# Per-token factors replicated over the partitions by four transposes of a column read with stride zero, in place of ones times a diagonal matrix

## Chip, core and metric

The kernel runs on one core of one Trainium2 chip. The metric is the device time of one execution in microseconds (us). Shown are the median of three runs and, for the reading of where time goes, one execution taken by the hardware profiler. Engines: PE is TensorE (PEld its weight loads), DVE VectorE, ACT ScalarE, POOL GpSimd, SP the engine that issues the transfers.

## What is computed

Two layers run over x of 8 sequences, 512 tokens and 512 features, all in float32. Each starts from a norm over the features whose factor belongs to a token. The second also quantises its hidden activations per token:

```
x = x + a_alpha * attention(gamma * rmsnorm(x) + beta)       # 16 heads
x = x + f_alpha * (silu(n @ gate.T) * (n @ hidden.T) @ out.T + out_b),  n = gamma * rmsnorm(x) + beta
h = x * (scale * rsqrt(mean(x * x) + EPS))
val, gate = split(h @ up_w.T);  h = val * gelu(gate)
s = 127.0 / clip(max(abs(h), axis=-1), 1e-05, None)          # one per token
hq = clip(round(h * s), -128.0, 127.0) / s
x = hq @ wq.T + x                                            # wq is ternary times its mean
```

## The kernel before, in words

Activations lie with features on the 128 partitions and the 512 tokens of a sequence along the free dimension. A sequence is a tile, so there are 8 tiles, and three stages: A (attention), B (the gated layer), C (the quantised layer). Each stage runs all 8 tiles before the next begins. In C the quantisation and the down product of tile t-1 run beside the up products of tile t, so C has nine tile slots, the last of which holds only the tail of tile 7. Every engine runs a program written by hand in a fixed order and waits on semaphores.

A per-token factor comes out of a reduction with tokens on the partitions: 4 columns of 128 values each, `[128, 4]`. It is needed along the free dimension, the same on every partition, `[128, 512]`. Going from the one to the other is called a spread here. Before, a spread had two steps. An elementwise operation multiplied the identity (read four times over) by the column values (each read 128 times over), which gave a `[128, 4, 128]` diagonal matrix in SBUF. One f32 matmul with a `ones` matrix as the stationary operand then summed over the partitions, which puts value q of column c in column 128c+q of every partition.

There are two users of it.

- **The norm.** `norm_sum` (L250, PE) sums the squares per token, `norm_start` (L257 to L264, DVE) makes a first guess of the reciprocal root, `norm_newton` (L274 to L280, POOL) refines it in 12 small operations and then builds the diagonal `rdiag` (L282). `norm_rows` (L287, PE) is the matmul, and `norm_copy` (L292, ACT) takes the bank to SBUF. It runs 24 times, once for each tile of each stage and one tile ahead of its use: ahead of the first tile, in slot 11 of 64 in A, behind step 11 of 16 in B, and ahead of step 12 in C. In A the PE's next scores and transposes wait for `norm_copy`, since the bank is the one that attention transposes use.
- **The quantisation.** `scales` (L998 to L1008, DVE) takes the maximum per token, makes `ascale` (its reciprocal) and `afac`, and builds two diagonals, `diag[0]` (L1006, with the factor 127) and `diag[1]` (L1008). In step 2 of the C tile, PE spreads both, L904 into C_BANK and L907 into N_BANK. DVE then scales and rounds from C_BANK (`quantise`, L981 and L988), ACT copies N_BANK to `fac` (L948), and ahead of step 3's weights ACT and DVE split the next up weights (L705, L709). PE's next value product waits for DVE's product of step 2 (L968). It runs 8 times, the last in the slot that has no up products.

The attention transposes (L427) already use the form that the change brings in: `pe.transpose` of a `[128, 128]` block of `P`, with the block as the stationary operand and the identity as the moving one.

The three waits that matter read:

```
pe.wait_ge(s_rd, T + 1)              # norm_rows: POOL's rdiag
pe.wait_ge(s_sc, 6 * (t - 1) + 5)    # L904: DVE's diag[0]
pe.wait_ge(s_sc, 6 * (t - 1) + 6)    # L907: DVE's diag[1]
```

Of the kernel before, what the change touches and what calls it, by code (L numbers as in the profile page):

```python
# [22 lines left out]
KT = D // 128  # L23
# [37 lines left out]
def build(nc, x, wA, wB, wC, wD, modw, cond, outb, out):  # L61
    F, R, BF, I = mybir.dt.float32, mybir.dt.float32r, mybir.dt.bfloat16, mybir.dt.int32
    ALU, ACT, AX = mybir.AluOpType, mybir.ActivationFunctionType, mybir.AxisListType
# [3 lines left out]
    with ctx:  # L67
        base = (nc.sbuf_base + 63) // 64 * 64

        def place(name, shape, dt, at):  # L70

            return nc.alloc_sbuf_tensor_at(name, shape, dt, offset=base + at)

        def sem(name):
            return ctx.enter_context(nc.semaphore(name))

        KB = 1024
        W, H, X, SM = 0, 96 * KB, 144 * KB, 209664

        ident = place("ident", [128, 128], F, SM)  # L80
        ones = place("ones", [128, 128], F, SM + 512)
# [7 lines left out]
        ascale = place("ascale", [128, 2, KT], F, SM + 2656)  # L89
        afac = place("afac", [128, KT], F, SM + 2688)  # L90
# [5 lines left out]
        xr = place("xr", [128, KT, L], F, 136 * KB)  # L96
        sq = place("sq", [128, L], F, X + 40 * KB)
        ss = place("ss", [128, L], F, X + 42 * KB)
        rdiag = place("rdiag", [128, KT, 128], F, X + 44 * KB)

        wq = place("wq", [128, 2, 3, KT, D], R, W)
        QK = place("QK", [96, 2, 2, 4, L], R, W + 48 * KB)
# [28 lines left out]
        mx = place("mx", [128, 2, L], F, W + 92 * KB)  # L131
        wdq = place("wdq", [128, JT, D], BF, X + 16 * KB)
        q = place("q", [128, 4, L], BF, X + 36 * KB)
        diag = [place(f"diag{i}", [128, KT, 128], F, X + at * KB) for i, at in enumerate((46, 40))]
        rawD = place("rawD", [128, 2, D], F, X + 56 * KB)
        fac = place("fac", [128, L], F, X + 58 * KB)

# [19 lines left out]
        s_nps = sem("s_nps")  # L157
        s_rc = sem("s_rc")
        s_nt = sem("s_nt")
        s_rd = sem("s_rd")  # L160
        s_hu = sem("s_hu")
        s_nb = sem("s_nb")
        s_nr = sem("s_nr")
# [51 lines left out]
        s_D = sem("s_D")  # L215

        SCALE = (NH / D) ** 0.5
        EYE = ident[:, :].rearrange("p (o q) -> p o q", o=1).to_broadcast([128, KT, 128])

        def spread(v):  # L220

            return v.rearrange("p (c o) -> p c o", o=1).to_broadcast([128, KT, 128])

        def mod(b, which, kt):

# [40 lines left out]
        def norm_newton(pool, T):  # L266

            c, r, half = nrm[:, 1], nrm[:, 2], nrm[:, 3]
            pool.wait_ge(s_rc, 4 * T + 4)
            for i in range(3):  # L270
                n = 12 * T + 4 * i
                if i:
                    pool.wait_ge(s_nt, n)
                pool.tensor_tensor(c, r, r, ALU.mult).then_inc(s_nt, 1)  # L274
                pool.wait_ge(s_nt, n + 1)
                pool.tensor_tensor(c, c, half, ALU.mult).then_inc(s_nt, 1)
                pool.wait_ge(s_nt, n + 2)
                pool.tensor_tensor(c, c, three_halves[:, :], ALU.add).then_inc(s_nt, 1)
                pool.wait_ge(s_nt, n + 3)
                pool.tensor_tensor(r, r, c, ALU.mult).then_inc(s_nt, 1)  # L280
            pool.wait_ge(s_nt, 12 * T + 12)
            pool.tensor_tensor(rdiag[:, :, :], EYE, spread(r), ALU.mult).then_inc(s_rd, 1)  # L282

        def norm_rows(pe, T, at):

            pe.wait_ge(s_rd, T + 1)
            pe.matmul(bank[at][:, :], ones[:, :], rdiag[:, :, :].rearrange("p c q -> p (c q)"),  # L287
                      start=True, stop=True).then_inc(s_nb, 1)

        def norm_copy(act_, T, at):  # L290
            act_.wait_ge(s_nb, T + 1)
# [587 lines left out]
        def pe_C(pe, t, par, prev=True, cur=True, norm=True):  # L879
            T, s = 2 * B + t, JT * (B + t)  # L880
            if cur:
                h_ready(pe, T)
                gate_up(pe, s, 0, par)
                if not prev:
                    pe.wait_ge(s_ab, B)
                    pe.matmul(bank[C_BANK][:, 0:B], ones[:, :], wsum[:, :], start=True,
                              stop=True).then_inc(s_wm, 1)
            if prev:
                pe.wait_ge(s_am, JT * t)
                for c in range(4):  # L890
                    mm = pe.transpose(bank[N_BANK][:, 128 * c:128 * c + 128],
                                      mx[:, 1 - par, 128 * c:128 * c + 128], ident[:, :])
                mm.then_inc(s_mt, 1)
            if cur:
                value_up(pe, s, 0, par)
                gate_up(pe, s + 1, 1, par)
                value_up(pe, s + 1, 1, par)

            def step(j, r, first=False):
                if cur:  # L900
                    gate_up(pe, s + j, r % 2, par)
                if prev and first:
                    pe.wait_ge(s_sc, 6 * (t - 1) + 5)
                    pe.matmul(bank[C_BANK][:, :], ones[:, :], diag[0][:, :, :].rearrange("p c q -> p (c q)"),  # L904
                              start=True, stop=True).then_inc(s_bs, 1)
                    pe.wait_ge(s_sc, 6 * (t - 1) + 6)
                    pe.matmul(bank[N_BANK][:, :], ones[:, :], diag[1][:, :, :].rearrange("p c q -> p (c q)"),  # L907
                              start=True, stop=True).then_inc(s_bf, 1)
                if cur:
                    value_up(pe, s + j, r % 2, par)  # L910
                if prev:
                    down(pe, t - 1, j - 2, (r - 2) % 4, first=first)

            step(2, 2, first=True)
            with pe.Fori(0, 2) as i:
                for r in range(4):
                    step(4 * i + (3 + r), 3 + r)
            for j in range(11, JT):
                if norm:
                    if prev and j == 11:  # L920
                        pe.wait_ge(s_fc, t)
                    norm_pe(pe, T + 1, j - 1)
                step(j, j)
            if prev:
                down(pe, t - 1, JT - 2, 2)
                down(pe, t - 1, JT - 1, 3, last=True)
# [31 lines left out]
        def dve_C(dve, t, par, prev=True, cur=True, norm=True):  # L958
# [34 lines left out]

            def scales():

                n = 6 * (t - 1)
                dve.wait_ge(s_mt, t)
                dve.reduce_max(amax[:, 0], bank[N_BANK][:, :].rearrange("p (c f) -> p c f", c=KT),  # L998
                               AX.X).then_inc(s_sc, 1)
                dve.wait_ge(s_sc, n + 1)  # L1000
                dve.tensor_scalar(amax[:, 1], amax[:, 0], 1e-5, None, ALU.max).then_inc(s_sc, 1)
                dve.wait_ge(s_sc, n + 2)
                dve.reciprocal(ascale[:, 0], amax[:, 1]).then_inc(s_sc, 1)
                dve.tensor_scalar(afac[:, :], amax[:, 1], wmean[:, 3:4], None, ALU.mult).then_inc(s_sc, 1)
                dve.wait_ge(s_sc, n + 4)
                dve.scalar_tensor_tensor(out=diag[0][:, :, :], in0=EYE, scalar=127.0, in1=spread(ascale[:, 0]),  # L1006
                                         op0=ALU.mult, op1=ALU.mult).then_inc(s_sc, 1)
                dve.tensor_tensor(diag[1][:, :, :], EYE, spread(afac[:, :]), ALU.mult).then_inc(s_sc, 1)  # L1008

            def output():  # L1010

# [356 lines left out]
```

## Time and profile before

| what | value |
|---|---|
| median of 3 runs | 2935.82 us (2931.84 to 2938.13) |
| the profiled execution's own time | 2935.13 us |
| its span in the profile | 2933.3 us |
| PE busy | 2834.0 us, 97% of the span |
| DVE, ACT, POOL busy | 57%, 47%, 19% |
| mean granted clock of PE | 0.988 |
| stages in the span | A to 955 us, B to 2031 us, C to the end |

The profile is of one execution, so its durations add up to its own 2935.13 us and not to the median. Matmuls are pipelined: a record of 590 ns for one matmul includes its fill and drain, and what it costs in a stream is read from the distance between starts. The granted clock is 1.00 at 2.4 GHz and 0.50 at 1.2 GHz. Where the program issues one f32 matmul of 512 columns, the trace has two instructions.

### The profile page before, as it was taken

How to read it: one execution, taken by the hardware profiler on the slowest of the kernel's cores; microseconds unless marked ns; L12 is line 12 of the kernel's file. 1: busy time of each engine (PE TensorE's matmuls, PEld its weight loads, DVE VectorE, ACT ScalarE, POOL GpSimd, SP SyncE). 2: the span in 40 equal slices, each digit the busy share in tenths (PEclk: the TensorE clock that was granted, in tenths of full speed). 3: DMA queues.
4: the chain of work that ended last, by engine and by line, in shares of the span. 5: the costliest groups of instructions: out<-in, count | busy, mean ns of one | idle time of the engine just before them, and what ended most of it. 6: DMA issues, size and time to landing. Idle time of an engine off the chain costs nothing.

```text
span 2933.3 us, 44908 instructions
## 1 busy us (share of the span) xinstructions
PE 2834.0 (97%) x14776; PEld 2216.6 (76%) x14826; DVE 1676.7 (57%) x2486; ACT 1378.6 (47%) x2592; POOL 561.1 (19%) x666
## 2 busy tenths in 40 slices
PE   7999999999999999999999999999999999999997
PEld 5777777777776888887888788888777777777774
DVE  4855756757568444535453435444666566566566
ACT  4865856758668343434343343334333333333331
POOL 2211211211112030303021211203113113113100
PEclk9999999999999999999999999999999999999999
DMA  5323323324234300101010101031101011011001
GB/s 169 81 73 100 86 75 82 88 73 97 72 93 144 122 15 36 38 13 50 0 50 0 50 0 50 15 129 61 43 33 43 1 43 43 0 43 43 0 29 44
DMA packets 51770, 163.22 MB, mean 56 GB/s; under 512 B 8608, under 2 KB 8608, under 8 KB 41888
## 3 DMA queue, kind: packets, MB, share of 16 engines
q1 hardware_dynamic: 51616, 161.26, 17.9%
q8 instruction: 86, 1.41, 0.2%
q14 instruction: 68, 0.56, 0.1%
HBM read 85.73 MB, written 25.17 MB: 38 GB/s over the span
## 4 chain that ended last, share of the span: by engine, by line
PE 77%; issue 13%; DVE 5%; POOL 3%; ACT 1%; DMA 0%; DVEq 0%; POOLq 0%; ACTq 0%; SPq 0%
PE bank L715 33%; PE bank L741 12%; PE bank L427 7%; PE bank L349 5%; PE bank L404 5%; PE bank L458 4%; PE bank L364 3%; PE bank L508 3%; PE bank L875 2%; DVE xr L844 1%; POOL ss L244 1%; PE bank L287 1%; DVE ytmp L841 1%; PE bank L250 1%; POOL sq L236 1%
## 5 line engine op out<-in xcount | busy, mean ns | idle before, releaser
L715 PE MATMUL bank<-h,up 128*128 128x512 f32 x6144 | 1474.1, 396 | 28.8 <-DVE hid L968 14.8
L715 PEld LDWEIGHTS bank<-h,up 128*128 128x128 f32 x6144 | 1153.4, 188 | 297.2 <-DVE hid L968 18.8
L420 ACT ACTIVATE P<-bank,negmax 128x512 f32<-128x512 f32 x512 | 352.5, 690 | 159.7 <-DVE negmax L409 155.3
L409 DVE TENSOR_REDUCE negmax<-bank 128x1 f32<-128x512 f32 x512 | 350.5, 686 | 124.4 <-PE bank L404 120.8
L732 ACT ACTIVATE act<-bank 128x512 f32<-128x512 f32 x256 | 152.5, 596 | 479.9 <-PE bank L715 462.2
L741 PE MATMUL bank<-hidden,dn 128*128 128x512 f32 x1536 | 367.7, 389 | 0.0
L771 DVE TENSOR_TENSOR prod<-bank,act 128x512 f32<-128x512 f32 x128 | 88.5, 691 | 457.3 <-PE bank L715 457.3
L427 PE MATMUL bank<-ident,P 128*128 128x128 f32 x2048 | 317.0, 278 | 22.0 <-ACT PT L439 19.9
L741 PEld LDWEIGHTS bank<-hidden,dn 128*128 128x128 f32 x1536 | 288.3, 188 | 59.9
L427 PEld LDWEIGHTS bank<-ident,P 128*128 128x128 f32 x2048 | 260.2, 143 | 79.7 <-ACT PT L439 20.9
L274 POOL TENSOR_TENSOR nrm<-nrm 128x4 f32<-128x4 f32 x72 | 29.9, 415 | 1471.4 <-DVE nrm L264 1467.6
L941 ACT ACTIVATE act<-hid 128x512 f32 (+1 forms) x128 | 80.9, 632 | 402.3 <-DVE hid L968 402.3
L404 PE MATMUL bank<-QK 96*128 96x512 f32 x512 | 231.5, 453 | 0.2 <-ACT P L420 0.2
L763 ACT ACTIVATE hidden<-prod 128x512 fp32r<-128x512 f32 x128 | 80.9, 632 | 306.3 <-DVE prod L771 306.3
L349 PE MATMUL bank<-h,wq 128*128 128x512 f32 x720 | 224.3, 423 | 0.0
L709 DVE TENSOR_TENSOR up<-rawB,up 128x1024 fp32r<-128x1024 f32 x128 | 167.4, 1308 | 94.9 <-ACT up L705 94.9
L968 DVE TENSOR_TENSOR hid<-bank,act 128x512 f32<-128x512 f32 (+1 forms) x128 | 88.1, 688 | 224.8 <-PE bank L715 194.4
L709 DVE TENSOR_TENSOR up<-rawC,up 128x1024 fp32r<-128x1024 f32 x128 | 167.6, 1309 | 71.1 <-ACT up L705 65.5
L441 DVE COPY PT<-bank 128x512 f32<-128x512 f32 x256 | 174.5, 682 | 7.0 <-PE bank L427 7.0
L439 ACT ACTIVATE PT<-bank 128x512 f32<-128x512 f32 x256 | 152.6, 596 | 40.7 <-issue 24.3
L309 POOL TENSOR_TENSOR h<-xn,h 128x512 fp32r<-128x512 f32 x92 | 119.0, 1294 | 267.0 <-ACT h L305 264.8
L296 POOL TENSOR_TENSOR xn<-xn,ss 128x512 f32<-128x512 f32 x92 | 133.6, 1483 | 189.4 <-ACT ss L292 189.4
(108 smaller groups left out, 2862.3 us busy)
## 6 DMA issues: line engine op xcount, KB each, us to landing
QK<-stage SPq DMA_DIRECT2D x384, 128.0 KB, 2.3
xn<-x SPq DMA_DIRECT2D x24, 1024.0 KB, 4.8
xr<-x SPq DMA_DIRECT2D x24, 1024.0 KB, 4.8
x<-xr SPq DMA_DIRECT2D x16, 1024.0 KB, 4.1
rawB<-wB SPq DMA_DIRECT2D x16, 768.0 KB, 6.1
rawC<-wC SPq DMA_DIRECT2D x16, 512.0 KB, 3.3
out<-xr SPq DMA_DIRECT2D x7, 1024.0 KB, 3.9
rawD<-wD SPq DMA_DIRECT2D x8, 512.0 KB, 5.9
```

Source lines behind the costliest of these rows:

```text
L296: dve.tensor_tensor(xn[:, kt], xn[:, kt], ss[:, :], ALU.mult).then_inc(s_xm, 1)
L349: mm = pe.matmul(bank[PJ_BANK[i]][:, :], wq[:, a, which, kt, 128 * FEATS[g]:128 * FEATS[g] + 128], h[:, 0, c, kt], start=(k == 0), stop=(k ...
L404: pe.matmul(bank[S_BANK[n % 3]][:, :], QK[:, g % 2, 0, hh, 128 * qt:128 * qt + 128], QK[:, g % 2, 1, hh], start=True, stop=True).then_inc( ...
L409: dve.reduce_max(negmax[:, n:n + 1], bank[S_BANK[n % 3]][:, :], AX.X, negate=True).then_inc(s_nm, 1)
L420: act_.activation(P[:, n % 4], bank[S_BANK[n % 3]][:, :], ACT.Exp, bias=negmax[:, n:n + 1], accum_out=sums[:, n // UN % 2, c:c + 1]).then_ ...
L427: mm = pe.transpose(bank[T_BANK[n % 2]][:, 128 * kt:128 * kt + 128], P[:, n % 4, 128 * kt:128 * kt + 128], ident[:, :])
L439: eng.activation(to, src, ACT.Copy).then_inc(s_evA, 1)
L441: eng.tensor_copy(to, src).then_inc(s_evV, 1)
L709: dve.tensor_tensor(up[:, p, 1], raw[:, j, 0:2 * D], up[:, p, 0], ALU.subtract).then_inc(s_ul, 1)
L715: mm = pe.matmul(bank[to][:, :], up[:, p, a, D * half + 128 * kt:D * half + 128 * kt + 128], h[:, par, c, kt], start=(k == 0), stop=(k == 11))
L732: act_.activation(act[:, p], bank[G_BANK][:, :], func).then_inc(s_act, 1)
L741: mm = pe.matmul(bank[Y_BANK[m]][:, :], dn[:, p, a, 128 * m:128 * m + 128], hidden[:, p, c], start=(first and k == 0), stop=(last and k == 2))
```

## The change

The diagonals, the operations that build them and their semaphore are gone. A new helper, `replicate`, writes each 128 columns of the bank with one transpose whose stationary operand is a single column of the factors, read 128 times over with stride zero. `norm_rows` waits for the 12th small operation of POOL instead of for the diagonal. In `scales` a small `[128, 4]` operation multiplies by 127. PE waits once, for the last of the five small DVE operations, and then issues the eight transposes of both spreads.

```
+        def replicate(pe, at, v):
+            for c in range(KT):
+                mm = pe.transpose(bank[at][:, 128 * c:128 * c + 128], v[:, c:c + 1].to_broadcast([128, 128]),
+                                  ident[:, :])
+            return mm
...
-            pool.wait_ge(s_nt, 12 * T + 12)
-            pool.tensor_tensor(rdiag[:, :, :], EYE, spread(r), ALU.mult).then_inc(s_rd, 1)
...
-            pe.wait_ge(s_rd, T + 1)
-            pe.matmul(bank[at][:, :], ones[:, :], rdiag[:, :, :].rearrange("p c q -> p (c q)"),
-                      start=True, stop=True).then_inc(s_nb, 1)
+            pe.wait_ge(s_nt, 12 * T + 12)
+            replicate(pe, at, nrm[:, 2]).then_inc(s_nb, 1)
...
-                    pe.wait_ge(s_sc, 6 * (t - 1) + 5)
-                    pe.matmul(bank[C_BANK][:, :], ones[:, :], diag[0][:, :, :].rearrange("p c q -> p (c q)"),
-                              start=True, stop=True).then_inc(s_bs, 1)
-                    pe.wait_ge(s_sc, 6 * (t - 1) + 6)
-                    pe.matmul(bank[N_BANK][:, :], ones[:, :], diag[1][:, :, :].rearrange("p c q -> p (c q)"),
-                              start=True, stop=True).then_inc(s_bf, 1)
+                    pe.wait_ge(s_sc, 5 * (t - 1) + 5)
+                    replicate(pe, C_BANK, ascale[:, 1]).then_inc(s_bs, 1)
+                    replicate(pe, N_BANK, afac).then_inc(s_bf, 1)
...
-                dve.wait_ge(s_sc, n + 4)
-                dve.scalar_tensor_tensor(out=diag[0][:, :, :], in0=EYE, scalar=127.0, in1=spread(ascale[:, 0]),
-                                         op0=ALU.mult, op1=ALU.mult).then_inc(s_sc, 1)
-                dve.tensor_tensor(diag[1][:, :, :], EYE, spread(afac[:, :]), ALU.mult).then_inc(s_sc, 1)
+                dve.wait_ge(s_sc, n + 3)
+                dve.tensor_scalar(ascale[:, 1], ascale[:, 0], 127.0, None, ALU.mult).then_inc(s_sc, 1)
```

## Rows read from the trace of the kernel before

**Rows 1.** The page, part 1: busy us, share of span, instructions of each engine.

```profile
PE 2834.0 (97%) x14776; PEld 2216.6 (76%) x14826; DVE 1676.7 (57%) x2486; ACT 1378.6 (47%) x2592; POOL 561.1 (19%) x666
```

**Rows 2.** The page, part 4: the chain that ended last, by engine.

```profile
PE 77%; issue 13%; DVE 5%; POOL 3%; ACT 1%; DMA 0%; DVEq 0%; POOLq 0%; ACTq 0%; SPq 0%
```

**Rows 3.** Groups by line: shapes, count | busy us, mean ns | idle before, releaser.

```profile
L287 PE MATMUL bank<-rdiag,ones 128*128 128x512 f32 x48 | 26.7, 640 | 8.5 <-POOL rdiag L282 8.5
L1004 DVE TENSOR_SCALAR afac<-amax,wmean 128x4 f32<-128x4 f32 x8 | 1.6, 200 | 0.0
```

**Rows 4.** Timeline (start us, us, what), stage A: two sets of four transposes.

```profile
82.71 0.60 PE L427 MATMUL bank<-ident,P 128*128 128x128 f32 x4
...
83.15 0.60 PE L468 MATMUL bank<-ident,Rb 128*128 128x128 f32 x4
```

**Rows 5.** Timeline, stage C, second tile's step 2 and the start of step 3.

```profile
2258.61 1.02 PE L904 MATMUL bank<-diag,ones 128*128 128x512 f32 x2
...
2259.47 1.02 PE L907 MATMUL bank<-diag,ones 128*128 128x512 f32 x2
...
2260.33 1.81 PEld L715 LDWEIGHTS bank<-h,up 128*128 128x128 f32 x8 [0.24 <-issue]
...
2260.61 0.60 ACT L948 ACTIVATE fac<-bank 128x512 f32<-128x512 f32 x1 [1.49 <-PE bank L907]
...
2262.18 1.61 DVE L709 TENSOR_TENSOR up<-rawC,up 128x1024 fp32r<-128x1024 f32 x1 [1.37 <-ACT up L705]
...
2268.74 3.01 PE L715 MATMUL bank<-h,up 128*128 128x512 f32 x12 [1.85 <-DVE hid L968]
```

**Rows 6.** Timeline, stage A, the norm of the next tile in slot 11.

```profile
878.28 1.02 PE L287 MATMUL bank<-rdiag,ones 128*128 128x512 f32 x2
878.48 0.60 ACT L439 ACTIVATE PT<-bank 128x512 f32<-128x512 f32 x1 [0.29 <-PE bank L427]
...
879.24 1.07 PE L458 MATMUL bank<-PT,V 128*32 128x256 f32 x16
...
879.64 0.60 ACT L292 ACTIVATE ss<-bank 128x512 f32<-128x512 f32 x1
```

**Rows 7.** Timeline, stage B, the norm behind step 11.

```profile
1059.29 1.02 PE L287 MATMUL bank<-rdiag,ones 128*128 128x512 f32 x2
```

**Rows 8.** Timeline, stage C, the norm ahead of step 12, second tile.

```profile
2215.24 1.04 POOL L282 TENSOR_TENSOR rdiag<-ident,nrm 128x512 f32<-128x512 f32 x1
...
2216.33 1.12 PE L287 MATMUL bank<-rdiag,ones 128*128 128x512 f32 x2 [0.39 <-POOL rdiag L282]
```

**Rows 9.** Timeline, stage C, the same place in the first tile.

```profile
2106.41 1.22 POOL L282 TENSOR_TENSOR rdiag<-ident,nrm 128x512 f32<-128x512 f32 x1
...
2107.68 1.58 PE L287 MATMUL bank<-rdiag,ones 128*128 128x512 f32 x2 [3.06 <-POOL rdiag L282]
```

**Rows 10.** Windows: stretch, busy of PE, PEld, DVE, ACT, POOL, granted clock, DMA.

```profile
2109.00:2111.00 2.00, 2.00 (x6) 1.56 (x5) 0.31 (x1) 0.00 (x0) 0.00 (x0) 0.50 0.01 4
...
2268.00:2272.00 4.00, 3.26 (x14) 2.39 (x15) 3.97 (x6) 2.06 (x3) 2.28 (x2) 1.00 0.00 0
```

**Rows 11.** Timeline, the norm of the first tile, ahead of everything.

```profile
10.26 1.78 PEld L250 LDWEIGHTS bank<-ones,ss 128*128 128x128 f32 x8 [10.26 <-issue]
...
18.18 1.04 POOL L282 TENSOR_TENSOR rdiag<-ident,nrm 128x512 f32<-128x512 f32 x1
...
19.28 2.07 PE L287 MATMUL bank<-rdiag,ones 128*128 128x512 f32 x2 [3.12 <-POOL rdiag L282]
21.45 0.60 ACT L292 ACTIVATE ss<-bank 128x512 f32<-128x512 f32 x1 [4.62 <-PE bank L287]
```

**Rows 12.** Timeline, the last tile slot of stage C.

```profile
2905.39 0.69 DVE L1006 SCALAR_TENSOR_TENSOR diag<-ident,ascale 128x512 f32<-128x512 f32 x1
...
2906.14 2.08 PE L904 MATMUL bank<-diag,ones 128*128 128x512 f32 x2 [7.29 <-DVE diag L1006]
...
2908.25 1.28 DVE L981 TENSOR_TENSOR hid<-hid,bank 128x512 f32<-128x512 f32 x2 [1.57 <-PE bank L904]
```

**Rows 13.** Windows, the last tile slot, same columns.

```profile
2908.00:2910.00 2.00, 1.99 (x4) 0.41 (x3) 1.75 (x4) 0.04 (x1) 0.00 (x0) 0.50 0.41 74
```

More of the change, by code:

```diff
@@ L98, in build @@
         ss = place("ss", [128, L], F, X + 42 * KB)
-        rdiag = place("rdiag", [128, KT, 128], F, X + 44 * KB)
         wq = place("wq", [128, 2, 3, KT, D], R, W)
@@ L133, in build @@
         q = place("q", [128, 4, L], BF, X + 36 * KB)
-        diag = [place(f"diag{i}", [128, KT, 128], F, X + at * KB) for i, at in enumerate((46, 40))]
         rawD = place("rawD", [128, 2, D], F, X + 56 * KB)
@@ L159, in build @@
         s_nt = sem("s_nt")
-        s_rd = sem("s_rd")
         s_hu = sem("s_hu")
@@ L217, in build @@
         SCALE = (NH / D) ** 0.5
-        EYE = ident[:, :].rearrange("p (o q) -> p o q", o=1).to_broadcast([128, KT, 128])
-        def spread(v):
-            return v.rearrange("p (c o) -> p c o", o=1).to_broadcast([128, KT, 128])
+        def replicate(pe, at, v):
[3 more added lines that the diff above has]
+            return mm
         def mod(b, which, kt):
@@ L994, in scales @@
             def scales():
-                n = 6 * (t - 1)
+                n = 5 * (t - 1)
                 dve.wait_ge(s_mt, t)
```

## The prediction

> **What bounds the kernel now.** I read the page's busy shares first. PE is busy 97% of the span and DVE 57% [rows 1], and the chain of work that ended last lies on PE for 77% of its length, with 3% on POOL [rows 2]. So a microsecond of PE work in the stream is worth a microsecond, unless PE stands next to a wait that another engine ends. Work taken from DVE or POOL is worth something only where PE waits for it. The groups by line show where that is: PE stood idle 8.5 us in all before the norm's spread, released by POOL's diagonal [rows 3]. The timeline of each stage then tells at which of the 40 spreads (24 of the norm, 16 of the quantisation, two in each of 8 tiles) this holds.
>
> **What a spread costs PE.** Two spreads stand back to back in stage C, and PE goes on with the up products behind them. The first starts at 2258.61, the second at 2259.47, the next weight load but one at 2260.33 [rows 5], so one spread takes 0.86 us of the stream. Four f32 transposes with a stationary operand of their own each, as in the new form, stand in stage A: from 82.71 to 83.15, 0.44 us [rows 4]. The saving is 0.42 us a spread. What no row shows is a stationary operand that is one column read with stride zero. The cheap end is 0.44. For the dear end the nearest row is the matmul that is removed, 0.86, which gives no saving on PE. The operand has the same type and size as in rows 4, only its addresses differ, so I take 0.44.
>
> The Trainium skill, TensorE: Matmul & The Clock Gate, section Back-to-back issue gap, gives about 81 ns for each pair of weight load and matmul of 128 columns. By that, as an estimate, four would take 0.32 us and the change would be worth some 4 us more. The rows of this kernel show 0.11 us each, and the sum goes by those.
>
> **The parts, each against the profiled execution's own time.**
>
> *Stage A, 8 norms: 0.4 us.* The spread runs from 878.28 to about 879.14, and the value products follow at 879.24 [rows 6]. They also need ACT's copy of transposed probabilities, which ends at 878.48 + 0.60 = 879.08, so at most 0.16 us can be won there. The copy of the factors stands behind other work of ACT and starts at 879.64, 0.5 us after the spread ended, and PE's next transposes wait for that copy. I take 0.05 us a tile, between 0 and 0.16. The place looks the same in all eight tiles. POOL's diagonal, 1.04 us, is hidden here.
>
> *Stage B, 8 norms: 3.4 us.* The spread stands in the stream with no idle time before it [rows 7], and nothing near it waits for ACT: 8 x 0.42.
>
> *Stage C, norms of tiles 2 to 7: 4.9 us.* POOL's last small operation is over when the diagonal starts at 2215.24. PE starts the spread at 2216.33, after 0.39 us of idle time for that diagonal [rows 8]. Without it PE needn't wait. 6 x (0.39 + 0.42) = 4.9.
>
> *Stage C, norm of the first tile: 2.7 us.* PE idled 3.06 us here. The spread could start at about 2106.45 instead of 2107.68, which is 1.2 us, and its own 0.42 come on top [rows 9]. After this pause the granted clock was 0.50 (1.2 GHz) from 2109 to 2111 [rows 10], which cost PE 1.0 us there. Elsewhere a pause of 1.85 us [rows 5] left it at 1.00 [rows 10]. The new pause is about 1.8 us, so I count the 1.0 us as won as well. Between 0 and 1.0 it is open.
>
> *Stage C, both spreads in tiles 1 to 7: 5.9 us.* PE's saving is 7 x 0.84. It must not come back at step 3, where PE waits 1.85 us for DVE's product. That wait ends a chain which starts at the second spread: ACT's copy waits for it 1.49 us and runs at 2260.61, the split of the next weights by ACT and then DVE follows at 2262.18 (DVE had waited 1.37 us), and DVE is busy from there to the product that releases PE at 2268.74 [rows 5]. Both ends of the wait move by 0.84 us, so the wait stays 1.85 us and the saving stays too. The two DVE diagonals (0.69 us each) give way to one operation of about 0.20 us, by the one of that size in rows 3. In these tiles PE reaches the spreads later than DVE's diagonals are ready, so that is worth nothing by itself.
>
> *The first tile's norm: 2.0 us.* All other engines wait for it. The spread can start at about 18.2 instead of 19.28, 1.1 us. The two matmuls took 2.07 us at the low rate of the start. Eight f32 weight loads took 1.78 us there, 0.22 each, so four transposes take 0.9 and some 0.3 until the last is written, 0.9 us less. ACT's copy at 21.45 and all behind it follow [rows 11].
>
> *The last tile slot: 1.0 us.* Nothing covers the spreads here. DVE's first diagonal starts at 2905.39, the matmuls follow at 2906.14, DVE goes on at 2908.25 [rows 12]. Now a 0.20 us operation comes at 2905.39, then four transposes of 0.9 + 0.3 us at the low clock, and DVE goes on at 2906.8: 1.5 us earlier. But PE came to the down products after 3.8 us of dense matmuls, and even so the granted clock was still 0.50 up to 2910 [rows 13]. With 1.8 us of transposes and a pause in their place, some down products will run at 0.50, and I take 0.5 us off.
>
> Sum: 0.4 + 3.4 + 4.9 + 2.7 + 5.9 + 2.0 + 1.0 = 20.3 us. From 2935.13 this gives 2914.8. The median of the runs lies 0.7 us above the profiled execution, and the runs spread over 6 us, so I say 2915. Of the 20.3 us, 13.0 are PE's 0.42 us at 31 spreads, and 7.3 are waits and clock.
>
> **The rivals.**
>
> *The saving of stage C is absorbed.* If the chain to DVE's product of step 2 hung on something that doesn't move (POOL's use of the same port beside DVE, or a transfer), PE would only come to its wait earlier, and the 5.9 us would turn into a longer wait there. For it: L709 there takes 1.61 us, longer than elsewhere, so something beside it counts. Against it: ACT's copy and DVE's split name the second spread as what released them [rows 5]. Time 2914.8 + 5.9 = 2920.7.
>
> *The replicated column is read slowly (the slower side).* The mechanism is PE's read of one address per partition 128 times. Each spread on the path costs x in place of 0.86. The other gains stay 7.3 us, 31 spreads count from the start and the 8 of stage A once they exceed their slack. Zero gain comes at 39 (x - 0.86) = 7.3, x = 1.05, or 0.26 us for a transpose against 0.11. At twice the rows' value, x = 0.88, the gain is about 7 us, 2928. At four times, x = 1.76, the kernel is 28 us slower, 2963. For it: no row shows such a load. Against it: DVE reads the identity and the factors with stride zero for its diagonals, at 0.69 us for 512 columns [rows 12], no more than its other operations of that size take. That is another reader, though.
>
> *The clock doesn't hold over transposes.* Where transposes don't keep the clock up, the first C tile's pause and its transposes together make 1.8 + 0.44 = 2.2 us, between the 1.85 us that did no harm and the 3.06 us that did. Its 1.0 us would not be won, and the last slot would run more down products at 0.50, 0.5 us. Inside the stream, 0.88 us of transposes is under the harmless 1.85 us. Time 2916.3. The Trainium skill, TensorE: Matmul & The Clock Gate, section Part 4: PE-mode transpose, says that a transpose doesn't count as PE-busy for the clock. No stretch of this trace has transposes alone, so it neither confirms nor refutes that.
>
> *More is won than counted.* In the C norms PE may start 0.15 us earlier still, stage A may give its full 0.16, and the clock after the first C pause may give 1.7 us. That is about 2.6 us more, 2912.
>
> **How the numbers follow.** Forecast 0.55, at 2915. The clock rival 0.15 and the larger gain 0.12 lie within 3 us of it. Absorbed in C 0.10. Slow read 0.08, of which half ends slower than before. What a measurement of this kernel can tell from no change is about 0.2%, 5.9 us. The range reaches down to 2907, by the larger gain and a fast set of runs, and up to 2923, past the absorbed case. The slow read is left out. Faster by over 0.2%: 0.93. Within: 0.03. Slower: 0.04.
>
> **What would show each step.** The new line's transposes have starts 0.11 us apart. The idle time of PE before the norm's spread falls from 8.5 us to about 4, all of it in the first tile of the kernel and of C. The wait for DVE's L968 at step 3 stays 1.85 us. Stage B is 3 to 4 us shorter and stage A less than 1.3. The clock after the first C tile's norm stays at 1.00. I am wrong if the weight loads of the replicated columns are longer than those of rows 4, or if the wait at step 3 has grown by what the spreads gave.

## The result, and the profile after

| | before | after |
|---|---|---|
| median of 6 runs | 2934.91 us (2931.84 to 2938.13) | 2914.95 us (2911.40 to 2917.36) |
| ratio | | 0.993, 95% interval 0.9919 to 0.9940 |
| the profiled execution's own time | 2935.13 us | 2911.76 us |
| its span | 2933.3 us | 2910.0 us |

The kernel is 20.0 us faster by the medians, and 23.3 us by the two profiled executions. Runs of one kernel spread over 6 us, and why they do is one of the findings below.

The page of the changed kernel, busy shares; then its groups by line (busy us, mean ns, idle time of the engine before them and its releaser):

```profile
PE 2817.0 (97%) x14856; PEld 2219.7 (76%) x14906; DVE 1670.9 (57%) x2478; ACT 1379.5 (47%) x2592; POOL 538.0 (18%) x642
```

```profile
L218 PE MATMUL bank<-ident,nrm 128*128 128x128 f32 x96 | 15.0, 280 | 3.7 <-POOL nrm L278 3.7
L218 PE MATMUL bank<-ident,ascale 128*128 128x128 f32 x32 | 5.3, 292 | 6.7 <-DVE ascale L998 6.7
L218 PE MATMUL bank<-ident,afac 128*128 128x128 f32 x32 | 5.3, 291 | 0.0
```

PE is 17.0 us less busy than in [rows 1]. It idles 3.7 us before a norm's spread instead of the 8.5 of [rows 3]. The other 6.7 us stand before the spread of the last slot, which nothing covers in either kernel.

**What a spread costs now.** The timeline of the second tile's step 2 in stage C, and the start of step 3 (start us, us, engine, line, what, idle before and releaser), is the place of [rows 5]:

```profile
2244.48 0.60 PE L218 MATMUL bank<-ident,ascale 128*128 128x128 f32 x4
...
2244.92 0.60 PE L218 MATMUL bank<-ident,afac 128*128 128x128 f32 x4
2245.12 0.69 DVE L973 TENSOR_TENSOR hid<-hid,bank 128x512 f32<-128x512 f32 x1 [2.03 <-PE bank L218]
...
2245.69 1.04 POOL L234 TENSOR_TENSOR ss<-xn 128x512 f32<-128x512 f32 x1 [18.49 <-PE bank L218]
2245.84 1.17 DVE L980 TENSOR_SCALAR q<-hid 128x512 bf16<-128x512 f32 x1
...
2247.22 1.77 DVE L704 TENSOR_TENSOR up<-rawC,up 128x1024 fp32r<-128x1024 f32 x1 [0.21 <-ACT up L700]
...
2253.94 2.42 PE L710 MATMUL bank<-h,up 128*128 128x512 f32 x7 [1.87 <-DVE hid L960]
```

The two spreads start 0.44 us apart, which is what four dense transposes took in [rows 4]. The saving of 0.42 us a spread is there in full at this place: from the first spread to the first down products it is 3.85 us where it was 4.71. Of the 0.86 us, 0.19 are lost between these down products and the up products behind them, so 0.67 us is left at step 3. The wait there is 1.87 us where it was 1.85. Over all tiles it is 13.6 us in 8 waits. But two rows between have changed. DVE waited 1.37 us for ACT's split before, and waits 0.21 us now. DVE's rounding of 128x512 takes 1.17 us here, where POOL's L234 runs beside it, and the split 1.77 in place of 1.61. The wait has kept its length and changed its cause. Two experiments below turn on this.

**Where the 23.3 us came from.** The same event is looked up in both traces, and the difference of its starts is the gain up to there:

| stretch | gain | predicted |
|---|---|---|
| the first tile's norm, to ACT's copy | 1.95 | 2.0 |
| A, 8 norms x 0.22 | 1.8 | 0.4 |
| B, 8 norms x 0.44 | 3.5 | 3.4 |
| B, a stretch at low clock at 1640 us that did not recur | 1.7 | |
| C, first tile's norm: wait 1.3, spread 0.4, clock 1.7 | 3.4 | 2.7 |
| C, norms of tiles 2 to 7, 6 x 1.08 | 6.5 | 4.9 |
| C, spreads of the factors, 6 x 0.67 and once 0.84 | 4.9 | 5.9 |
| last slot | 0.3 | 1.0 |

The rows add up to 24.1 us, against the 23.3 measured, and they come that close only because what stands in no row nearly cancels. At the first product of B the gain is 6.15 us, 2.4 us more than the rows up to there. A low-clock stretch at 36 to 43 us takes back 1 us of the start's gain, and one at 177 us, shorter in this execution, gives 1.6 us. At the end of A a copy on DVE, for which PE had waited 0.74 us, took 0.41 us where it had taken 1.52 us beside a POOL operation. Between the last spread of A and B the gain grows by 1.1 us, a part that the prediction does not have (0.3 to 1.1 us in five other profiles of the new spread). In C four low-clock stretches stand against two of the kernel before that are in no row, which takes back 3.4 us. So 23.3 us is one execution's sum, and the medians' 20.0 us is the better figure for the change.

**Stage A.** Timeline of a norm's spread, the place of [rows 6] in an earlier tile:

```profile
300.55 0.60 PE L218 MATMUL bank<-ident,nrm 128*128 128x128 f32 x4
...
300.75 0.60 ACT L434 ACTIVATE PT<-bank 128x512 f32<-128x512 f32 x1 [0.29 <-PE bank L422]
301.08 1.07 PE L453 MATMUL bank<-PT,V 128*32 128x256 f32 x16
...
301.91 0.60 ACT L287 ACTIVATE ss<-bank 128x512 f32<-128x512 f32 x1
302.56 0.66 PE L422 MATMUL bank<-ident,P 128*128 128x128 f32 x4
```

The value products start at 301.08, while ACT's copy at 300.75 ends at 301.35. So they don't wait for that copy, and the bound of 0.16 us, which came from it, was wrong: PE wins its 0.42. What gives part of it back is the other event that the prediction names. PE's next transposes at 302.56 wait for the norm's copy, which stands behind other work of ACT and ends at 302.51. What is left is 0.22 us a tile.

**Norms of C.** Timeline of the second tile's, the place of [rows 8]:

```profile
2201.84 1.04 PE L870 MATMUL bank<-q,wdq 128*128 128x512 bf16 x4
2201.90 0.20 POOL L278 TENSOR_TENSOR nrm<-nrm 128x4 f32<-128x4 f32 x1
...
2202.71 0.60 PE L218 MATMUL bank<-ident,nrm 128*128 128x128 f32 x4
```

PE no longer waits for POOL. From the last down products before it to the spread it is 0.87 us. Before, it was 1.42, from 2214.91 to the 2216.33 of [rows 8]. So the diagonal had held PE up for 0.55 us rather than the 0.39 that the row gave as idle time, since the modelled end of a matmul lies behind the moment from which PE could have gone on. By the products of the next step the gain in this tile has grown by 1.08 us, from 13.07 to 14.15: 0.55, the 0.42, and 0.1 that the starts alone do not assign. With the diagonal kept and waited for (the second experiment below) the same step is 0.32 to 0.48 us in these six tiles, so the wait is worth 0.6 to 0.7 us in each.

**The clock.** Windows of the changed kernel (us; PE, PEld, DVE, ACT, POOL busy and count; granted clock; DMA):

```profile
2095.00:2097.00 2.00, 1.93 (x11) 1.68 (x12) 2.00 (x3) 0.71 (x1) 0.02 (x1) 1.00 0.09 13
2097.00:2099.00 2.00, 2.00 (x10) 1.63 (x9) 0.15 (x1) 0.43 (x1) 0.00 (x0) 1.00 0.31 118
2115.00:2120.00 5.00, 5.00 (x17) 3.92 (x16) 2.47 (x6) 4.73 (x7) 2.58 (x2) 0.66 0.00 0
2146.00:2149.00 3.00, 3.00 (x9) 2.35 (x8) 2.97 (x4) 1.72 (x3) 1.19 (x1) 0.50 0.00 0
```

Behind the first C norm, whose wait is now 1.77 us, the clock stays at 1.00 as predicted (0.50 in [rows 10]). But from 2115, 2146, 2255 and 2689 us it is low. The first of these is in the same tile, 20 us later, behind a wait of 2.53 us for DVE's split at 2114.61, which had left the clock alone in the kernel before (2.55 us there). The other three stand behind the wait of some 1.85 us at step 3 that I had called harmless from one tile of the trace before. The kernel before has such stretches too, at 1644, 2108, 2600 and 2709 us:

```profile
2600.00:2603.00 3.00, 3.00 (x8) 1.66 (x8) 2.10 (x4) 0.35 (x1) 0.00 (x0) 0.50 0.00 0
```

Each lasts some 3.4 us at 1.2 GHz in place of 2.4 and costs half of that, 1.7 us. There were 4 of them behind waits of B and C in this kernel's profile and 4 in that of before, though not in the same tiles. Profiles of the experiments had from 1 to 5.

**The last slot.** Timeline from the spread on, the place of [rows 12], then windows:

```profile
2882.46 1.12 PE L218 MATMUL bank<-ident,ascale 128*128 128x128 f32 x4 [6.65 <-DVE ascale L998]
...
2883.37 1.06 PE L218 MATMUL bank<-ident,afac 128*128 128x128 f32 x4
2883.62 1.28 DVE L973 TENSOR_TENSOR hid<-hid,bank 128x512 f32<-128x512 f32 x2 [1.21 <-PE bank L218]
...
2885.70 15.87 PE L870 MATMUL bank<-q,wdq 128*128 128x512 bf16 x63 [1.26 <-DVE q L980]
...
2901.61 0.69 DVE L1008 TENSOR_TENSOR ytmp<-bank,fac 128x512 f32<-128x512 f32 x1 [2.92 <-PE bank L870]
```

```profile
2888.00:2890.00 2.00, 2.00 (x7) 0.64 (x5) 2.00 (x6) 0.00 (x0) 0.00 (x0) 0.51 0.63 262
2890.00:2892.00 2.00, 2.00 (x11) 0.94 (x10) 2.00 (x5) 0.00 (x0) 0.00 (x0) 1.00 0.00 0
```

DVE goes on 1.2 us after the first transpose, as predicted. But the clock, which in both kernels fell while PE stood idle ahead of the spread, is back at 1.00 only at 2890.0, 7.5 us after the spread's start, where it took some 4.2 us before (2906.14 to 2910.4). DVE's wait for the down products, 1.66 us before, has become 2.92. Most of what the spread won was lost there, in this execution. From the transposes ahead of the wait (PE's L891, now L886) to the end of the span the kernel before took 35.1 us and this profile 34.8, a gain of 0.3 us. Four later profiles with the same last slot took 34.0 to 34.6, a gain of 0.5 to 1.1 us.

### The profile page after: what moved, and what is told of

Same layout as the page of the kernel before. It is cut to its first block, busy times and chain, and to the rows that moved or that the text cites. A ratio compares the mean times of both kernels' runs of the same rounds, so it can differ in the third digit from the quotient of the medians.

```text
span 2910.0 us, 45015 instructions
## 1 busy us (share of the span) xinstructions
PE 2817.0 (97%) x14856; PEld 2219.7 (76%) x14906; DVE 1670.9 (57%) x2478; ACT 1379.5 (47%) x2592; POOL 538.0 (18%) x642
## 4 chain that ended last, share of the span: by engine, by line
PE 90%; DVE 5%; issue 3%; ACT 1%; DMA 0%; POOL 0%; DVEq 0%; ACTq 0%; SPq 0%; POOLq 0%
PE bank L710 44%; PE bank L736 12%; PE bank L422 8%; PE bank L344 5%; PE bank L399 5%; PE bank L453 4%; PE bank L870 4%; PE bank L359 3%; PE bank L503 3%; DVE xr L839 1%; DVE ytmp L836 1%; PE bank L248 1%; PE bank L218 1%; PE bank L463 0%; PE bank L1192 0%
## 5 line engine op out<-in xcount | busy, mean ns | idle before, releaser
L710 PE MATMUL bank<-h,up 128*128 128x512 f32 x6144 | 1466.5, 394 | 28.6 <-DVE hid L960 13.6
```

The source lines that it names most:

```text
L710: mm = pe.matmul(bank[to][:, :], up[:, p, a, D * half + 128 * kt:D * half + 128 * kt + 128], h[:, par, c, kt], start=(k == 0), stop=(k == 11))
```

## The experiments

**One half of the change.** The norm's half alone, put into the kernel before:

```
-            pool.wait_ge(s_nt, 12 * T + 12)
-            pool.tensor_tensor(rdiag[:, :, :], EYE, spread(r), ALU.mult).then_inc(s_rd, 1)
-            pe.wait_ge(s_rd, T + 1)
-            pe.matmul(bank[at][:, :], ones[:, :], rdiag[:, :, :].rearrange("p c q -> p (c q)"), ...)
+            pe.wait_ge(s_nt, 12 * T + 12)
+            replicate(pe, at, nrm[:, 2]).then_inc(s_nb, 1)
```

> The kernel before with the norm's half of the change alone: its 24 spreads are four transposes and POOL's diagonal is gone, while the quantisation keeps both DVE diagonals and both matmuls. Theory (the gain is a sum of PE's 0.42 us at each spread on its path and of waits that end): without the quantisation's part the kernel gives up 7 x 0.84 us in the C tiles and about 1 us in the last slot, so the gain over the kernel before is 13 us, 2922 us. Rival (the quantisation's part is absorbed by PE's wait for DVE at step 3): nothing is given up, 2915 us. Low-clock episodes that fall otherwise can move either by 3 us.

Measured 2920.21 us (2917.02 to 2921.84) beside 2936.09 for the kernel before, ratio 0.9942 (0.9929 to 0.9956). That is 16 us, near the 13 expected. The changed kernel's median is 5 us lower, and 9 us lower in its second comparison below. So the quantisation's half is not absorbed. Its size, with runs that spread over some 5 us, is known no better than that, and it agrees with the 4.9 us of the table.

**The diagonal kept, only to be waited for.** In the changed kernel POOL builds `rdiag` again and PE waits for it before its transposes:

```
+            pool.wait_ge(s_nt, 12 * T + 12)
+            pool.tensor_tensor(rdiag[:, :, :], EYE, spread(r), ALU.mult).then_inc(s_rd, 1)
-            pe.wait_ge(s_nt, 12 * T + 12)
+            pe.wait_ge(s_rd, T + 1)
```

> The changed kernel, but POOL still builds the norm's diagonal and PE waits for it ahead of the transposes, so only the wait is back and PE's work stays at four transposes. Theory: lost are 1.1 us at the start, 1.2 us in the first C tile and about 0.66 us in each of the six other C tiles, 6.3 us together, and nothing in A and B; 2921 us. Rival (POOL's diagonal cost nothing, all of the gain is PE's shorter spread): 2915 us. Rival (removing the wait is most of the norm's gain): over 2925 us.

Measured 2920.53 us (2919.50 to 2921.75), ratio 0.9945 (0.9932 to 0.9959). The list of waits (what waits for what, us, count, longest) has PE's waits back:

```profile
PE bank L226 <- POOL rdiag L289: 9.0, 8, 3.1
```

So the wait for POOL is worth about 6 us, and the other 14 of 20 are PE's shorter spreads and the rest of the parts.

The same profile tests the clock's part at the first norm of C. PE's pause there is 3.06 us again, as in [rows 9]. The timeline, then the window:

```profile
2101.10 0.65 PE L226 MATMUL bank<-ident,nrm 128*128 128x128 f32 x4 [3.06 <-POOL rdiag L289]
```

```profile
2101.00:2104.00 3.00, 2.90 (x15) 2.46 (x16) 1.73 (x2) 0.00 (x0) 0.05 (x1) 1.00 0.35 87
```

The clock stayed at 1.00 behind it, and fell only at 2120 us, in the 2.54 us wait for DVE's split. So the shorter pause is not shown to be what kept the clock up in the changed kernel.

**Is a stride-zero column read like a dense block?** Four more transposes, dense, ahead of each spread:

```
             for c in range(KT):
+                pe.transpose(bank[at][:, 128 * c:128 * c + 128], ident[:, :], ident[:, :])
+            for c in range(KT):
```

> The changed kernel with four more transposes ahead of each spread, into the same bank, whose stationary operand is the dense identity; the column transposes then overwrite them. Theory (a column read with stride zero loads like a dense block): both sets have starts 0.11 us apart, and the kernel pays 0.44 us for each of 29 spreads in B and C, about 0.2 us for each of 8 in A, 0.9 us at the start and 1.5 us in the last slot, 17 us together, 2932 us. Rival (the column read is slower or faster than a dense one): the two sets have different distances between starts.

Measured 2927.18 us (2923.03 to 2928.47), ratio 0.9963 (0.9949 to 0.9976), 12 us over the changed kernel, or 16 us over its second comparison, where 17 were expected. The price is read more sharply in the timeline of a B norm, where the next up products follow at 1057.46:

```profile
1056.67 0.60 PE L218 MATMUL bank<-ident 128*128 128x128 f32 x4
...
1056.99 0.47 PEld L220 LDWEIGHTS bank<-ident,nrm 128*128 128x128 f32 x4
1057.10 0.60 PE L220 MATMUL bank<-ident,nrm 128*128 128x128 f32 x4
1057.43 1.67 PEld L712 LDWEIGHTS bank<-h,up 128*128 128x128 f32 x8
```

The dense four take 0.43 us, from 1056.67 to 1057.10. The stride-zero four take 0.44 us, from their first weight load at 1056.99 to the next operand's at 1057.43. A column read with stride zero costs nothing extra.

In the last slot of this run transposes alone, 16 of them, stand where the kernel before has its dense matmuls. They start at 2899.53 with the clock at 0.50. The first down products, then two windows:

```profile
2903.22 6.04 PE L872 MATMUL bank<-q,wdq 128*128 128x512 bf16 x24
```

```profile
2902.00:2904.50 2.50, 2.49 (x10) 1.27 (x9) 2.50 (x6) 0.60 (x1) 0.00 (x0) 0.50 0.49 108
2905.00:2907.00 2.00, 2.00 (x11) 0.94 (x10) 2.00 (x6) 0.00 (x0) 0.00 (x0) 1.00 0.66 279
```

The clock is back at 1.00 some 1.4 us after the first down product, behind 3.7 us of transposes. In the changed kernel's profile it took 4.3 us from there, behind 1.8 us of transposes and a pause of 1.26 us.

**What sets the wait at step 3? First try.** ACT's copy of `fac` is moved behind steps 2 to 9, so that the split of the next weights does not stand behind it. In the changed kernel, and in the kernel before:

```
-            if prev:
-                act_.wait_ge(s_bf, t)
-                act_.wait_ge(s_y, KT * (B + t - 1))
-                act_.activation(fac[:, :], bank[N_BANK][:, :], ACT.Copy).then_inc(s_fc, 1)
             if cur:
                 with act_.Fori(0, 2) as i:
...
+            if prev:
+                act_.wait_ge(s_bf, t)
+                act_.wait_ge(s_y, KT * (B + t - 1))
+                act_.activation(fac[:, :], bank[N_BANK][:, :], ACT.Copy).then_inc(s_fc, 1)
```

> The changed kernel with ACT's copy of the second spread moved from ahead of step 2's weights to behind step 9. Theory (PE's wait of 1.85 us at step 3 is the end of a chain from the second spread through this copy and the splits of the next weights): the splits start about 1.4 us earlier, the wait falls to about 0.5 us in each of seven tiles, 9 us faster than the changed kernel, and 3 us more where low-clock episodes behind that wait go as well: 2903 to 2906 us. Rival (the wait hangs on DVE's load and its contention with POOL): the wait stays above 1.5 us and the time at 2915 us.

> The same move of ACT's copy in the kernel before. Theory (the spread's saving and the wait's length are independent, since both ends of the wait move with the spreads): the gain is again 9 to 12 us, 2923 to 2926 us, and the distance to the changed kernel with the same move stays 20 us. Rival (the longer spreads gave cover to the chain): the gain is another one here, by more than 3 us.

In the changed kernel: 2909.55 us (2909.21 to 2914.30), ratio 0.9908 (0.9893 to 0.9923), which misses the 2903 to 2906 us expected, and the wait has not moved. The list of waits, then the timeline of DVE and POOL in step 2:

```profile
PE bank L710 <- DVE hid L960: 13.7, 8, 1.8
```

```profile
2250.23 1.04 POOL L234 TENSOR_TENSOR ss<-xn 128x512 f32<-128x512 f32 x1 [18.49 <-PE bank L218]
2250.38 1.17 DVE L980 TENSOR_SCALAR q<-hid 128x512 bf16<-128x512 f32 x1
...
2251.47 2.06 DVE L704 TENSOR_TENSOR up<-rawC,up 128x1024 fp32r<-128x1024 f32 x1
```

DVE's split no longer waits for ACT at all, and takes 2.06 us instead. My chain through ACT's copy does not hold here. In the kernel before it holds in part: 2930.72 us (2928.79 to 2935.50) beside 2936.94, ratio 0.9983 (0.9974 to 0.9992). That is 6 us where 9 to 12 were expected. PE's waits for DVE's product, 14.8 us in 9 before, become:

```profile
PE bank L715 <- DVE hid L968: 7.6, 9, 1.6
```

In the second tile the wait is 0.61 us in place of the 1.85 of [rows 5]. So the prediction's chain was that of the kernel before, or half of it, and in the changed kernel another one of about the same length has come in its place. What ends the other half in the kernel before, no run shows. The 2909.55 us of the changed kernel's version lies 5 and 2 us below the changed kernel's two medians (the second is below), with intervals that overlap, and its profile does not show where that would come from.

**Second try: POOL.** The trace names it. L234, POOL's first square of the next norm, comes 0.77 us after the second spread starts. POOL had been idle for 18.49 us and was released by PE's spread. That release is `pool.wait_ge(s_bf, ...)` in POOL's loop of stage C. It protected the memory that the diagonal `diag[1]` shared with POOL's `sq`, and with the diagonals gone it protects nothing. The edit of the changed kernel:

```
                 for par in (0, 1):
-                    pool.wait_ge(s_bf, 2 * i + (1 + par))
                     pool_norm(pool, 2 * i + (2 * B + 2 + par), par)
```

> The changed kernel without POOL's wait for the second spread in stage C. The wait kept POOL's squares off the memory that a diagonal and the squares shared; with the diagonal gone it guards nothing. POOL then starts the next tile's squares when its data has landed, about 10 us earlier, and is done before DVE's first quantisations. Theory (in the changed kernel PE's wait of 1.85 us at step 3 comes from DVE operations that are lengthened by POOL's beside them): L980 and L704 behind the spread shrink from 1.17 and 1.77 us to 0.43 and 1.22 us, the wait in each of seven tiles goes to near 0, 10 to 13 us faster than the changed kernel, and 2 to 3 us more from low-clock episodes behind that wait: 2900 to 2905 us. Rival (DVE is only lengthened elsewhere, in the output and the maximum ahead of the spread, which becomes late): PE waits at the spread instead, and the time stays above 2911 us.

Measured 2900.87 us (2900.00 to 2902.55), ratio 0.9881 (0.9866 to 0.9896), 14 us under the changed kernel's first median and 11 us under its second, which was taken beside it. POOL's first square now starts at 2231.41, before the spread. The waits, and the timeline of step 2 and the start of step 3:

```profile
PE bank L710 <- DVE hid L960: 3.3, 2, 2.4
```

```profile
2245.39 0.43 DVE L980 TENSOR_SCALAR q<-hid 128x512 bf16<-128x512 f32 x1
...
2246.77 1.23 DVE L704 TENSOR_TENSOR up<-rawC,up 128x1024 fp32r<-128x1024 f32 x1 [0.95 <-ACT up L700]
...
2248.34 6.04 PE L710 MATMUL bank<-h,up 128*128 128x512 f32 x24
```

The rounding is 0.43 us again, the split 1.23, DVE waits 0.95 us for ACT's split, and PE runs through into step 3. The waits account for 10 of the 11 to 14 us. With them most of the pauses of C are gone behind which the clock fell (3 such stretches left in this profile, one of them in C, and 4 in the changed kernel's), which gives 1.7. What is left is within what runs differ by.

The Trainium skill, SBUF — State Buffer, section Who interferes with whom, says that VectorE and GpSimd share one port pair, and that an instruction which needs it holds it from start to end while the other engine blocks. The traces agree: beside POOL, DVE's rounding goes from 0.43 to 1.17 us and its split from 1.23 to 2.06, while L973, which reads one of its operands from a bank, stays at 0.67 to 0.69.

**Stage A, the copy first.** In the changed kernel's slot 11 ACT's norm copy is put ahead of its work on the probabilities:

```
+                if n == ROWS_SLOT:
+                    norm_copy(act_, b + 1, T_BANK[1])
                 if n >= 3:
                     probs(act_, b, n)
-                if n == ROWS_SLOT:
-                    norm_copy(act_, b + 1, T_BANK[1])
```

> The changed kernel with ACT's copy of the norm factors ahead of the softmax exponentials of slot 11 in stage A, not behind them. Theory (in A the saving of PE was half lost because the next transposes wait for this copy): the copy runs about 0.5 us earlier and PE's transposes with it, up to 0.2 us a tile are won, 1.6 us together, unless the exponentials, 0.6 us later, delay the scores by as much: 2913 to 2918 us. Rival (the wait for the copy does not matter in A): no change in the time up to the next tile's first spread.

Measured 2909.16 us (2907.49 to 2913.16), ratio 0.9908 (0.9893 to 0.9923). In the trace the gain at each spread of A is 0.43 to 0.44 us where it was 0.22, so A then wins the whole price of the spread. That is 1.7 us together. The medians lie 5.8 us under the changed kernel's first and 2.3 us under its second, and what goes beyond 1.7 can't be told from the spread of the runs.

**The changed kernel once more,** beside runs of the kernel before of its own:

> The changed kernel once more, as the reference of the three runs beside it. Every theory: 20 us below the kernel before, 2915 us, and low-clock episodes in other places than in the first profile.

Measured 2911.47 us (2911.13 to 2917.61) beside 2936.76, ratio 0.9923 (0.9909 to 0.9936). Its stretches of low clock behind waits lie at 1636, 2117, 2148 and 2472 us, so two of the four are in other tiles than in the first profile. Its last slot gains 0.9 us over the kernel before. The change measures 20 to 25 us, which is what one can say of it.

**The clock of the last slot.** While DVE makes the factors of the last tile, PE runs 28 matmuls into a bank that nobody reads:

```
+            if not cur:
+                pe.wait_ge(s_act, s)
+                for _ in range(28):
+                    pe.matmul(bank[G_BANK][:, :], wdq[:, 0, 0:128], q[:, 0], start=True, stop=True)
```

> The changed kernel with 28 bf16 matmuls into an unused bank in the last slot of stage C, while PE would wait 6.7 us for DVE. They compute nothing that is used. Theory (in the last slot the change left PE at 1.2 GHz for longer, and the down products became the bound): the granted clock is 1.00 from the spreads on, DVE's last wait for PE falls from 2.92 to about 1.6 us, and the spreads are 0.5 us shorter; 1.8 us faster than the changed kernel, 2913 us. Rival (the low clock there costs nothing, DVE is the bound): no change, and the wait stays 2.9 us.

Measured 2913.97 us (2911.25 to 2917.85), ratio 0.9928 (0.9915 to 0.9942), which is not to be told from the changed kernel. The profile tells more. The window behind the spread, and DVE's wait for the down products:

```profile
2886.00:2890.00 4.00, 3.93 (x17) 1.56 (x17) 4.00 (x10) 0.00 (x0) 0.00 (x0) 1.00 0.58 217
```

```profile
2901.08 0.69 DVE L1012 TENSOR_TENSOR ytmp<-bank,fac 128x512 f32<-128x512 f32 x1 [1.66 <-PE bank L870]
```

The clock is 1.00 and DVE's wait 1.66 us again. From the spread's start to the end of the span it is 25.7 us, against 27.5 in the changed kernel's first profile, 26.9 in its second and 27.2 (2906.14 to 2933.3) before. The low clock had cost 1.2 to 1.8 us there.

**All four edits** (copy first in A, `fac` late, POOL's wait dropped, the last slot kept warm):

> The changed kernel with all four edits: ACT's copy of the norm factors early in stage A, ACT's copy of the second spread behind step 9 in C, POOL's wait gone, PE kept busy in the last slot. Theory (the gains add up): 1.8 us from A, 10 to 13 us from C, 1.8 us from the last slot, and up to 3 us from episodes: 2896 to 2902 us. Rival (they overlap): no faster than the best of them alone.

Measured 2894.02 us (2891.68 to 2895.95), ratio 0.9854 (0.9839 to 0.9869). That is 43 us under the kernel before, 21 us under the changed kernel's first median and 17 under its second, and a little more than the 2896 to 2902 us expected. It is the best version, and some two thirds of what it adds is POOL's one wait.

## Why the prediction was right, and which of its steps were not

The time (2914.95 us) came out as forecast, but as the sum of right terms and of errors that cancelled.

- **The price of a spread, 0.44 for 0.86 us: right.** It is shown by the starts in the changed kernel and by the dense transposes set beside the new ones. With it stage B (3.5 for 3.4) is right. The slow read did not happen. The Trainium skill, TensorE: Matmul & The Clock Gate, section Back-to-back issue gap, gives 81 ns for such a pair. The trace disagrees for these f32 transposes, at 0.11 us each.
- **The start: right,** 1.95 for 2.0.
- **Stage A: mis-sized,** 0.22 us a tile for 0.05, outside the bound of 0.16. The bound rested on the value products' waiting for an ACT copy, and they start before it ends. The end of A gave 1.1 us more, through a DVE copy no longer slowed beside POOL, a term that the sum does not have.
- **Norms of C, tiles 2 to 7: mis-sized,** 1.08 us for 0.81. The idle time in the row understates what PE was held up by, and the distance between starts gives 0.55 us for it. Keeping POOL's diagonal takes 0.6 to 0.7 us off each of these tiles and costs 6 us in all, which shows the mechanism.
- **First norm of C: the wait and the spread right,** 1.7 us for 1.7. **The clock's part came out by luck.** The clock stayed up behind the spread, and that was worth 1.7 us for 1.0, since the 0.50 of [rows 10] lasted 3.4 us and not the two shown. But with the pause back at 3.06 us it stayed up too, and in the changed kernel it fell 20 us later in the same tile. That the shorter pause kept it up is not shown.
- **"A pause of 1.85 us leaves the clock at 1.00": wrong.** It was read from one tile. In both kernels such a pause is sometimes followed by some 3.4 us at 0.50. The rule of when it is, I don't have. It is much of what the runs' spread is made of. For the 33 runs of the kernel before that stand beside the experiments, the mean granted clock of each is on record: those at 0.986 took 2938.7 us on average, at 0.987 2936.5, at 0.988 2933.8, at 0.989 2930.8. A mean clock lower by 0.001 is some 5.9 us at 0.50, by estimate 2.9 us of time, and the runs show 2.3 to 3.0. The six runs of the changed kernel have 0.987 and 0.988, as the kernel before has in the middle, so the 20 us are not the clock's.
- **The spreads of the factors in C: mis-sized, 4.9 us for 5.9, and the reason right only for the kernel before.** In six tiles 0.67 us of the 0.84 is left, and why 0.17 to 0.19 is lost behind the first down products stays open. The rest of the saving stayed and so did the wait of 1.85 us. But the step "both ends of the wait move, since the chain starts at the second spread through ACT's copy" holds before (taking the copy out of it halves the wait) and not after. After, POOL's squares, released by the same spread, lengthen DVE's operations. Since that release moved with the spread too, the saving was not absorbed. The rival had named POOL's port as something that doesn't move. It was there, and it moved.
- **The last slot: right in its size by most profiles,** 0.3 us in the first profile of the changed kernel and 0.5 to 1.1 in four others, for 1.0. Taken off was 0.5 us for the clock, and the clock cost 1.2 to 1.8 by the run that kept it up. The prediction expected the clock back later behind transposes and a pause than behind dense matmuls, and so it was. From the spread's start it took 5.8 to 7.5 us in the five profiles, and 3.9, 4.2 and 5.5 us in the three profiles with the diagonals' matmuls there. The Trainium skill, TensorE: Matmul & The Clock Gate, section Part 4: PE-mode transpose, says that transposes don't count as PE-busy for the clock. The first two profiles compared would fit this, 7.5 us behind the first transpose and 4.2 us behind the first dense matmul. The run with 16 transposes speaks against it, with 5.1 us in all and 1.4 us behind its first down product. The pause of 0.9 to 1.3 us between transposes and down products, which only the changed kernel has, is an equal candidate, and no run separates them. The spreads inside the stream left the clock at 1.00.

## What to carry to other kernels

Price an operation in a full PE stream by the distance between starts with what follows it, not by its record and the modelled idle time. When a buffer goes, look for the waits that protected its memory on engines that the change doesn't touch: here one such wait on POOL was worth 11 to 14 us, where the change itself was worth 20 to 25. A wait that keeps its length may have changed its cause, so read what ends it anew in the changed kernel before the next edit.

## What was not expected of the hardware

- A stationary operand that is one column read 128 times with stride zero loads like a dense block, 0.11 us for each 128 columns with its transpose.
- Pauses of PE of 1.8 to 1.9 us in a stream otherwise full leave the granted clock at 1.00 in most tiles, and in others are followed by some 3.4 us at 0.50, at a cost of 1.7 us. A pause of 3.06 us was followed by 0.50 in the kernel before and by 1.00 in another run. The same kernel differs in it from one execution to the next.
- A 128x512 rounding on DVE took 0.43 us alone and 1.17 beside a POOL operation of that size, and POOL's sum took 2.15 us there. Moving POOL's work by 14 us, with no change in what it does, took 10 us off PE's waits.
